# Gates that travel with the scattered rows, plain sums at the end, and early loads four in flight ahead of the last landing

## The chip, the cores and the metric

The kernel runs on one core of a Trainium2 chip. The metric is the device time of one execution in microseconds (us). Data lie in an on-chip memory of 128 partitions; TensorE multiplies matrices into its accumulator banks, VectorE, ScalarE and GpSimd work element by element, and SyncE only issues transfers. Each engine has its own instruction stream, and they meet at semaphores.

## The reference

The input is `x`, 8 rows of 512 tokens with 128 features. Four layers follow one another: causal attention with 16 heads, a mixture of experts, a block of linear attention and a gated MLP, and the same mixture of experts again. What the change touches is the mixture:

```python
xn = (x - mu) * jax.lax.rsqrt(var + LN_EPS) * gamma + beta
probs = jax.nn.softmax(xn @ Wr + br, axis=-1)          # 8 experts
scores, idx = jax.lax.top_k(probs, K)                  # K = 2
full = relu(xn @ W1_e + b1_e) @ W2_e + b2_e            # for each expert e
c = jnp.einsum('ef,efh->eh', jax.nn.relu(b1), W2) + b2
c_total = c.sum(axis=0)
output = jnp.sum(scores[..., None] * (sel_full - c_sel + c_total), axis=2)
return residual + output
```

So a token gets, from each of its two experts, that expert's output plus a constant of the expert, times the token's gate (its score) for it.

## The kernel before

**Layout.** `x_sb` holds the residual stream, eight rows of four tiles of 128 tokens. A mixture has four steps. *Route* (`Route`, once per row of 512 tokens): layer norm without gamma and beta, logits, the two best experts, and for every token and choice a slot in a DRAM array `xg` in which each expert has a region. GpSimd then scatters the normalised rows with an indirect DMA, eight of 128 rows for a row of tokens. Such a row has `W` = 130 floats: 128 features, the token's number and the lower of its two expert ids. *Plan*: the number of blocks of 256 rows of each expert; the ends of the regions are padded from `fill`. *Expert blocks* (`Experts`), 36 in the first mixture and 35 in the second. *Combine*: a token's two results lie in two halves of a DRAM array `yg`, that of the expert with the lower id in the first ("early") and the other in the second ("late"), so that two plain loads and two adds per row finish the mixture.

**One expert block.** SyncE loads 256 rows (`f_x_xb`), TensorE transposes them, VectorE makes `f_x_xbT` (gamma and beta, line 1126), TensorE multiplies by W1 (line 1090), ScalarE makes four relus (line 1111), TensorE multiplies by W2 (line 1100), VectorE adds the expert's constant `moe_const` for each of the block's two tiles (`f_x_yb`, line 1146), and GpSimd scatters each tile to `yg` (line 1158). The destination comes from `finish`: `f_x_second` is 4096 where this expert isn't the token's lower one (line 1132), `f_x_this_to` adds the token's number (line 1137), a cast makes `f_x_to` (line 1143). `f_x_to` and `f_x_yb` have one buffer for each tile of a block, so the cast waits until the scatter of the same tile in the block before has landed. VectorE's order per block is `finish` up to `this_to`, `prepare` of the next block (copy of the two tags, line 1122, and `xbT`), then cast and add for each tile. TensorE starts the next block's W1 products when `xbT` is there.

**Gates.** `dve_gates`, six small VectorE operations per row, orders a token's two gates by expert id and keeps them in `gates`. In the MLP stage it stands behind the slots (line 674) and ahead of the normalisation of the next row (line 406); the last row's stands behind the plan. In attention it stands at one place inside each row, in the first mixture's last row behind the plan.

**Combine.** `dve_early` and `dve_late` make four products and adds per row, one for each tile of 128x128 (lines 758 and 767). In the second mixture early rows land in `z_sb` and late rows in `act_h`, and ScalarE stores each finished row to the output. There are eight buffers for late rows (`ring` = 8). `sp_work` orders SyncE's loads at the end: the stores of all experts but the last have landed, early rows 0 to 3, the last stores have landed, early rows 4 to 7, eight late rows. In the first mixture `ring` is 2: two early and two late rows are loaded at once, VectorE adds early rows 0 and 1 right after the blocks, and the other six rows are combined inside the linear attention, two rows ahead of the row that it works on.

**Linear attention and MLP.** The linear attention runs over eight rows and within a row over eight steps of four heads; VectorE works down a list per step, in which `dve_early` stands at step 3 and `dve_late` at step 4. In the MLP stage the route of the second mixture is interleaved with the rows: x add and statistics of row b − 1, the places and slots of row b − 2, normalisation and selection of row b − 1. GpSimd computes a power for the norm of a row (line 367), then scatters the row before it in two halves of four (line 703).

## Time and profile before

| what | us |
|---|---|
| median of three runs | 1335.34 |
| the three runs | 1331.35, 1335.34, 1336.68 |
| the profiled execution | 1336.18 |
| its span, first to last instruction | 1333.9 |

The mean granted clock of TensorE was 0.958 of full speed. By the timeline the attention runs to 523 us of the span, a transition to 555, the first expert blocks from there to 696, the linear attention to 1019, the MLP to 1162, the second expert blocks from 1168 to 1308, and the end of the last combine to 1333.9. A row of the timeline gives the start in us, the duration in us (of a group of like instructions from the first start to the last end or their sum, with its count behind the x), the engine, the line, the operation with output<-inputs, and in brackets how long the engine had been idle just before and what released it. PEld is TensorE's weight load, which overlaps its products. Names that begin with `f_` belong to the mixture.

### The profile page before, as it was taken

To read this page: it belongs to the slowest core of one execution; us is meant where nothing else is said; L and a number is where in the kernel's file an instruction comes from. 1 tells how busy PE (TensorE), PEld (TensorE's weight loads), DVE (VectorE), ACT (ScalarE), POOL (GpSimd) and SP (SyncE) were. 2 spreads that over 40 slices of the span, in tenths; PEclk is the share of its full clock that TensorE was granted. 3 is DMA by queue.
4 is the path that set the end of the run, shared out by engine and by line. 5 is a ranking of instruction groups with operands and counts; after the bars stand their busy time and mean duration, and the time that the engine had idled before them with its cause. 6 is when DMAs were issued, how large, how long until landed. Compare 5 with 4: busy or idle time off the path is not lost. (4 is left out here: it accounts for less than half of the span.)

```text
span 1333.9 us, 26704 instructions
## 1 busy us (share of the span) xinstructions
PE 1201.3 (90%) x7787; PEld 913.0 (68%) x7787; DVE 923.5 (69%) x3634; ACT 829.8 (62%) x2478; POOL 507.8 (38%) x619
## 2 busy tenths in 40 slices
PE   6999999999999998699975999999996988199991
PEld 4666676666666665499964777777774656189991
DVE  6788888888888875444446888888873676344446
ACT  5898888888989885244432565565555666044440
POOL 2111334142414232545442343443432366635452
PEclk9999999999999999799997999999997999599996
DMA  9100000000000000222222000000000011222226
GB/s 291 53 2 1 12 7 11 7 13 6 17 5 13 7 11 3 77 72 72 69 78 72 9 9 9 9 1 1 1 1 1 13 39 39 74 61 71 70 74 203
DMA packets 54443, 52.90 MB, mean 40 GB/s; under 512 B 7341, under 2 KB 43098, under 8 KB 54330
## 3 DMA queue, kind: packets, MB, share of 16 engines
q1 hardware_dynamic: 36320, 29.39, 7.7%
q0 software_dynamic: 8928, 17.84, 4.0%
q10 hardware_dynamic: 9082, 4.33, 1.1%
q8 instruction: 51, 0.84, 0.3%
q14 instruction: 62, 0.51, 0.1%
HBM read 29.48 MB, written 22.05 MB: 39 GB/s over the span
## 5 line engine op out<-in xcount | busy, mean ns | idle before, releaser
L1462 ACT ACTIVATE prob<-prob,negmax 128x256 f32<-128x256 f32 (+3 forms) x512 | 283.2, 556 | 37.5 <-DVE negmax L1556 37.4
L1556 DVE CUSTOM_DVE_ANT_0 prob<-bank,mask 128x256 f32<-128x256 f32 (+3 forms) x512 | 224.6, 481 | 32.9 <-PE bank L1272 31.2
L1640 POOL TENSOR_TENSOR Vs<-Vh_sb,rinv 128x512 f32<-128x512 f32 x64 | 66.7, 1042 | 355.9 <-DVE rinv L1534 355.9
L1158 POOL DMA_INDIRECT expert_out<-f_x_yb,f_x_to x142 | 139.4, 981 | 155.3 <-DVE f_x_yb L1146 130.8
L1284 PE MATMUL bank<-prob,Vs 128*64 128x512 f32 (+3 forms) x1024 | 153.6, 442 | 2.9 <-POOL Vs L1640 2.8
L703 POOL DMA_INDIRECT expert_in<-f_xn,f_slot x128 | 126.5, 988 | 48.9 <-issue 30.9
L1090 PE MATMUL bank<-f_x_xbT,W_sb 128*128 128x256 f32 x568 | 138.1, 387 | 1.5 <-DVE f_x_xbT L1126 1.5
L1111 ACT ACTIVATE f_x_hid<-bank,cols 128x256 f32<-128x256 f32 x144 | 63.8, 474 | 91.7 <-PE bank L1090 91.7
L1090 PEld LDWEIGHTS bank<-f_x_xbT,W_sb 128*128 128x128 f32 x568 | 104.6, 194 | 14.5 <-DVE f_x_xbT L1126 2.5
L1284 PEld LDWEIGHTS bank<-prob,Vs 128*64 128x64 f32 x1024 | 64.1, 137 | 72.8 <-issue 62.9
L1111 ACT ACTIVATE prob<-bank,cols 128x256 f32<-128x256 f32 x140 | 62.1, 474 | 82.1 <-PE bank L1090 82.1
L1143 DVE CAST f_x_to<-f_x_this_to 128x1 int32<-128x1 f32 x142 | 21.3, 150 | 116.1 <-DMA expert_out<-f_x_yb,f_x_to 115.9
L1462 ACT ACTIVATION_READ_ACCUMULATOR prob<-prob,negmax 128x1 f32 x512 | 97.6, 191 | 0.0
L1851 ACT ACTIVATE yT_hi<-bank 128x512 fp32r<-128x512 f32 x64 | 38.3, 598 | 90.1 <-PE bank L1778 90.1
L1983 DVE SCALAR_TENSOR_TENSOR z_sb<-bank,ro,z_sb 128x128 f32<-128x128 f32 x256 | 88.3, 345 | 6.4 <-POOL ro L1917 2.9
L1272 PE MATMUL bank<-Q_hi,K_hi 64*128 64x256 f32 (+3 forms) x512 | 89.5, 345 | 2.3 <-DVE K_lo L1524 2.3
L1272 PE MATMUL bank<-Q_lo,K_hi 64*128 64x256 f32 (+3 forms) x512 | 83.2, 320 | 0.0
L1272 PE MATMUL bank<-Q_hi,K_lo 64*128 64x256 f32 (+3 forms) x512 | 82.7, 319 | 0.0
L1858 ACT ACTIVATE junk<-bank 128x128 f32<-128x128 f32 x256 | 68.7, 274 | 16.8 <-PE bank L460 4.8
L1272 PEld LDWEIGHTS bank<-Q_hi,K_hi 64*128 64x128 f32 x512 | 48.6, 186 | 42.9 <-issue 39.8
L458 PE MATMUL bank<-WVO_hi,yT_hi 128*128 128x256 f32 x256 | 74.5, 291 | 2.4 <-DVE z_sb L1983 2.4
L460 PE MATMUL bank<-WVO_hi,yT_lo 128*128 128x256 f32 x256 | 72.2, 282 | 0.0
(270 smaller groups left out, 3186.6 us busy)
## 6 DMA issues: line engine op xcount, KB each, us to landing
f_x_xb<-expert_in SPq DMA_DIRECT2D x73, 130.0 KB, 2.2
z_sb<-expert_out SPq DMA_DIRECT2D x20, 256.0 KB, 3.6
expert_out<-f_x_yb,f_x_to POOLq DMA_INDIRECT x142
expert_in<-fill ACTq DMA_DIRECT2D x16, 130.0 KB, 3.0
x_sb<-in_L_attn_a_x_dram SPq DMA_DIRECT2D x8, 256.0 KB, 6.3
W_sb<-in_L_ffn_W_dram SPq DMA_DIRECT2D x1, 2048.0 KB, 9.9
expert_in<-f_xn,f_slot POOLq DMA_INDIRECT x128, 2.4
act_h<-expert_out SPq DMA_DIRECT2D x8, 256.0 KB, 5.7
```

The lines of the kernel that those rows point to most:

```text
L458: nc.tensor.matmul(ps, lhsT_hi, rhs_hi, start=True, stop=False)
L460: return nc.tensor.matmul(ps, lhsT_lo, rhs_hi, start=False, stop=stop)
L703: pool.indirect_dma_start(xg, bass.IndirectOffsetOnAxis(ap=self.slot[:, u, t, k:k + 1], axis=0), self.norm.xn_sb[:, u, t, :], None).then_i ...
L1090: nc.tensor.matmul(self.bankH[c][:, 0:BLK], W1_sb[:, e, c * P:(c + 1) * P], self.xbT[:, :], start=True, stop=True).then_inc(self.up_done[c ...
L1111: nc.scalar.activation(self.hid[:, c, :], self.bankH[c][:, 0:BLK], ACT.Relu, bias=b1_col[:, e * FC + c:e * FC + c + 1]).then_inc(self.hid_ ...
L1158: pool.indirect_dma_start(yg, bass.IndirectOffsetOnAxis(ap=self.to[:, t:t + 1], axis=0), self.yb[:, t, :], None).then_inc(self.stored[t], 16)
L1272: mm = nc.tensor.matmul(score_bank(i, a), left[r, g % 2, tile], right[r, g % 2, 0:width[i]], start=(right is Q_hi and left is K_hi), stop= ...
L1284: mm = nc.tensor.matmul(bankZ[heads, 0:width[i]], Vs[:, g % 2, i, heads], prob[:, g % 2, a, columns(i)], start=(i == 3), stop=(i == 2), sk ...
L1462: nc.scalar.activation(mine, mine, ACT.Exp, scale=-1.0, bias=negmax[:, g % 2, i, a:a + 1], accum_out=rowsum[:, g % 2, i, a:a + 1]).then_in ...
L1556: nc.vector.tensor_tensor_reduce(out=prob[:, g % 2, a, columns(i)], in0=score_bank(i, a), in1=mask[:, T - width[i]:], scale=-1.0, scalar=H ...
L1858: ins = nc.scalar.activation(junk[:, s % 2, m, :], bankO[s % 2 * 2 + m // 2][:, m % 2 * (DB + D):m % 2 * (DB + D) + DB], ACT.Square, accum ...
L1983: nc.vector.scalar_tensor_tensor(out=tile, in0=bankO[s % 2 * 2 + m // 2][:, o:o + D], scalar=ro[:, s % 2, m:m + 1], in1=tile, op0=ALU.mult ...
```

## The change

A scattered row gets four more floats: 128 features, two gates in the order of the scores, the token's number, the lower id, and both ids (`W` = 134). `dve_gates` and `gates` go. In the expert blocks three small operations pick the gate of this expert and the destination, and one add makes `gate_to`, gate and destination side by side. ScalarE makes `gated_const`, the expert's constant times the gate, for both tiles behind its relus; VectorE's add becomes a product of the bank by the gate plus `gated_const`, and it waits for `gated_const` ahead of the first tile. What lies in `yg` is then gated already, so the combine is one plain add of 128x512 for an early row and one for a late row, and semaphores count rows in place of tiles. GpSimd writes a word behind its last scatter (`all_issued`), and VectorE waits for it before the first early add, in both mixtures. SyncE loads the second mixture's early rows 4 to 7 each when the row four before it has landed, all ahead of its wait for the last stores. In the startup two counts become one, and the gates' zeros are not written.

```diff
...
@@ -36,7 +36,8 @@
 BLK = 256
 BT = BLK // P
 MAX_BLOCKS = B * T // BLK
-W = D + 2
+GATE, TOKEN, LOW_ID, IDS = D, D + TOP, D + TOP + 1, D + TOP + 2
+W = IDS + TOP
...
-        spare = sb("spare", [1, 16])
-        gates = sb("gates", [P, (B + 1) * NT, TOP])
+        spare = sb("spare", [1, 17])
...
-            CONSTS = 21
+            CONSTS = 22
...
             def dve_ids(self, dve, b, u):
 
                 self.settle(dve, b, self.TOPID)
-                nc.vector.tensor_copy(self.topidf[:, :, :], self.topid[:, :, :]).then_inc(self.step, 1)
-                nc.vector.tensor_tensor(self.gate[:, :, :], self.top[:, :, 0:TOP],
+                tags = self.norm.xn_sb[:, u, :, :]
+                nc.vector.tensor_copy(tags[:, :, IDS:IDS + TOP], self.topid[:, :, 0:TOP]).then_inc(self.step, 1)
+                nc.vector.tensor_tensor(tags[:, :, GATE:GATE + TOP], self.top[:, :, 0:TOP],
                                         self.rrec[:, :, :].to_broadcast([P, NT, TOP]), ALU.mult).then_inc(self.step, 1)
 
             def dve_is_k(self, dve, b, u):
                 self.settle(dve, b, self.IDS)
-
-                nc.vector.tensor_copy(self.norm.xn_sb[:, u, :, D], token[:, bass.ds(b * NT, NT)]
-                                      ).then_inc(self.tagged, 1)
-                nc.vector.tensor_tensor(self.norm.xn_sb[:, u, :, D + 1], self.topidf[:, :, 0], self.topidf[:, :, 1],
+                tags = self.norm.xn_sb[:, u, :, :]
+                nc.vector.tensor_copy(tags[:, :, TOKEN], token[:, bass.ds(b * NT, NT)]).then_inc(self.tagged, 1)
+                nc.vector.tensor_tensor(tags[:, :, LOW_ID], tags[:, :, IDS], tags[:, :, IDS + 1],
                                         ALU.min).then_inc(self.tagged, 1)
                 for k in range(TOP):
                     nc.vector.tensor_tensor(self.is_k[:, k, :, :],
                                             expert_id[:, :].unsqueeze(1).to_broadcast(self.wide),
-                                            self.topidf[:, :, k:k + 1].to_broadcast(self.wide),
+                                            tags[:, :, IDS + k:IDS + k + 1].to_broadcast(self.wide),
                                             ALU.is_equal).then_inc(self.step, 1)
...
-            def dve_gates(self, dve, b, u):
-
-                first, second = self.topidf[:, :, 0:1], self.topidf[:, :, 1:2]
-                nc.vector.tensor_tensor(self.below[:, 0, :, :], first, second, ALU.is_lt).then_inc(self.gate_step, 1)
-                nc.vector.tensor_tensor(self.below[:, 1, :, :], first, second, ALU.is_gt).then_inc(self.gate_step, 1)
-                dve.wait_ge(self.gate_step, 6 * b + 2)
-                for k, part in enumerate((self.kept_gate, self.turned_gate)):
-                    nc.vector.tensor_tensor(part[:, :, :], self.gate[:, :, :],
-                                            self.below[:, k, :, :].to_broadcast([P, NT, TOP]),
-                                            ALU.mult).then_inc(self.gate_step, 1)
-                dve.wait_ge(self.gate_step, 6 * b + 4)
-                for k in range(TOP):
-                    nc.vector.tensor_tensor(gates[:, b * NT:(b + 1) * NT, k], self.kept_gate[:, :, k],
-                                            self.turned_gate[:, :, 1 - k], ALU.add).then_inc(self.gate_step, 1)
...
                 if b >= self.ring:
-                    sp.wait_ge(self.late_added, (b + 1 - self.ring) * NT)
+                    sp.wait_ge(self.late_added, b + 1 - self.ring)
...
             def dve_early(self, dve, b):
                 self.early_landed(dve, b)
-                for t in range(NT):
-                    tile = x_sb[:, b * NT + t, :]
-                    nc.vector.scalar_tensor_tensor(
-                        out=tile, in0=self.early[:, b * NT + t, :], scalar=gates[:, b * NT + t, 0:1],
-                        in1=tile, op0=ALU.mult, op1=ALU.add).then_inc(self.early_added, 1)
+                row = x_sb[:, b * NT:(b + 1) * NT, :]
+                nc.vector.tensor_tensor(row, row, self.early[:, b * NT:(b + 1) * NT, :],
+                                        ALU.add).then_inc(self.early_added, 1)
 
             def dve_late(self, dve, b):
                 self.late_landed(dve, b)
-                dve.wait_ge(self.early_added, (b + 1) * NT)
-                for t in range(NT):
-                    tile = x_sb[:, b * NT + t, :]
-                    nc.vector.scalar_tensor_tensor(
-                        out=tile, in0=self.late[b % self.ring][:, t, :], scalar=gates[:, b * NT + t, 1:2],
-                        in1=tile, op0=ALU.mult, op1=ALU.add).then_inc(self.late_added, 1)
+                dve.wait_ge(self.early_added, b + 1)
+                row = x_sb[:, b * NT:(b + 1) * NT, :]
+                nc.vector.tensor_tensor(row, row, self.late[b % self.ring], ALU.add).then_inc(self.late_added, 1)
...
@@ -1070,9 +1047,10 @@
                 ahead = min(combine.ring, AHEAD_ROWS)
                 for b in range(ahead):
                     combine.load_early(sp, b)
+                for b in range(ahead, combine.ring):
+                    combine.early_landed(sp, b - ahead)
+                    combine.load_early(sp, b)
                 stores_landed(end16)
-                for b in range(ahead, combine.ring):
-                    combine.load_early(sp, b)
                 for b in range(combine.ring):
                     combine.load_late(sp, b)
 
@@ -1111,6 +1089,12 @@
                         nc.scalar.activation(self.hid[:, c, :], self.bankH[c][:, 0:BLK], ACT.Relu,
                                              bias=b1_col[:, e * FC + c:e * FC + c + 1]
                                              ).then_inc(self.hid_ready[c], 1)
+                    act.wait_ge(self.gate_to_ready, k + 1)
+                    for t in range(BT):
+                        act.wait_ge(self.y_ready[t], k)
+                        ins = nc.scalar.activation(self.gated_const[:, t, :], moe_const[:, e, :], ACT.Copy,
+                                                   scale=self.gate_to[:, t, 0:1])
+                    ins.then_inc(self.const_ready, 1)
 
                 self.each_block(act, n, relu)
 
@@ -1118,8 +1102,8 @@
                 def prepare(k, k16):
 
                     dve.wait_ge(self.loaded, k16 + 16)
-                    dve.wait_ge(self.this_to_ready, k)
-                    nc.vector.tensor_copy(self.meta[:, :, :], self.xb[:, :, D:D + 2]).then_inc(self.meta_ready, 1)
+                    dve.wait_ge(self.gate_to_ready, k)
+                    nc.vector.tensor_copy(self.meta[:, :, :], self.xb[:, :, D:]).then_inc(self.meta_ready, 1)
                     for c in range(FC):
                         dve.wait_ge(self.up_done[c], k)
                     dve.wait_ge(self.transposed, k + 1)
...
                 def finish(e, row, k, k16):
 
                     dve.wait_ge(self.meta_ready, k + 1)
-                    nc.vector.tensor_scalar(self.second[:, :], self.meta[:, :, 1], float(e), float(B * T),
-                                            ALU.not_equal, ALU.mult).then_inc(self.second_known, 1)
-                    dve.wait_ge(self.second_known, k + 1)
+                    gate, low_id, first_id = self.meta[:, :, 0:TOP], self.meta[:, :, LOW_ID - D], self.meta[:, :, IDS - D]
+                    nc.vector.tensor_scalar(self.part[:, :, 1], low_id, float(e), float(B * T),
+                                            ALU.not_equal, ALU.mult)
+                    nc.vector.scalar_tensor_tensor(out=self.part[:, :, 0], in0=first_id, scalar=float(e),
+                                                   in1=gate[:, :, 0], op0=ALU.is_equal,
+                                                   op1=ALU.mult)
+                    nc.vector.scalar_tensor_tensor(out=gate[:, :, 1], in0=first_id, scalar=float(e),
+                                                   in1=gate[:, :, 1], op0=ALU.not_equal,
+                                                   op1=ALU.mult).then_inc(self.parts_known, 1)
+                    dve.wait_ge(self.parts_known, k + 1)
                     for t in range(BT):
-                        dve.wait_ge(self.to_ready[t], k)
-                    nc.vector.tensor_tensor(self.this_to[:, :], self.second[:, :], self.meta[:, :, 0],
-                                            ALU.add).then_inc(self.this_to_ready, 1)
+                        dve.wait_ge(self.y_ready[t], k)
+                    nc.vector.tensor_tensor(self.gate_to[:, :, :], self.part[:, :, :],
+                                            self.meta[:, :, 1:3], ALU.add).then_inc(self.gate_to_ready, 1)
                     prepare(k + 1, k16 + 16)
-                    dve.wait_ge(self.this_to_ready, k + 1)
+                    dve.wait_ge(self.gate_to_ready, k + 1)
                     for t in range(BT):
                         dve.wait_ge(self.stored[t], k16 + (PRIMED - START))
                         nc.vector.tensor_copy(self.to[:, t:t + 1],
-                                              self.this_to[:, t:t + 1]).then_inc(self.to_ready[t], 1)
+                                              self.gate_to[:, t, 1:2]).then_inc(self.to_ready[t], 1)
+                        if t == 0:
+                            dve.wait_ge(self.const_ready, k + 1)
                         dve.wait_ge(self.down_done[t], k + 1)
-                        nc.vector.tensor_tensor(self.yb[:, t, :], self.bankY[t][:, 0:D],
-                                                moe_const[:, e, :], ALU.add).then_inc(self.y_ready[t], 1)
+                        nc.vector.scalar_tensor_tensor(
+                            out=self.yb[:, t, :], in0=self.bankY[t][:, 0:D], scalar=self.gate_to[:, t, 0:1],
+                            in1=self.gated_const[:, t, :], op0=ALU.mult, op1=ALU.add).then_inc(self.y_ready[t], 1)
...
                 _, end16 = self.each_block(pool, n, store)
+                nc.gpsimd.memset(spare[:, 16:17], 0.0).then_inc(self.all_issued, 1)
                 for t in range(BT):
...
-                                if g == ROUTE_RANK:
-                                    route.dve_gates(dve, b - 1, 1 - u)
...
-                    route.dve_gates(dve, B - 1, 1)
                     experts.dve_work(dve, counts)
+                    dve.wait_ge(experts.all_issued, 1)
                     for b in range(2):
                         combine.dve_early(dve, b)
...
-                            if b < LAST:
-                                route.dve_gates(dve, b, slot_of(b))
...
-                        route.dve_gates(dve, LAST, slot_of(LAST))
                         experts.dve_work(dve, counts)
+                        dve.wait_ge(experts.all_issued, 1)
                         for b in range(B):
                             combine.dve_early(dve, b)
...
```

## Rows read from the trace of the kernel before

**Rows 1.** the page's first part: busy us (share of the span) and count, by engine
```profile
PE 1201.3 (90%) x7787; PEld 913.0 (68%) x7787; DVE 923.5 (69%) x3634; ACT 829.8 (62%) x2478; POOL 507.8 (38%) x619
```

**Rows 2.** timeline, 1270 to 1334: start, us, engine, line, operation, [idle <- releaser]
```profile
1285.10 0.28 DVE L1146 TENSOR_TENSOR f_x_yb<-bank,moe_const 128x128 f32<-128x128 f32 x1
...
1286.17 0.55 DVE L1126 TENSOR_SCALAR f_x_xbT<-bank,cols 128x256 f32<-128x256 f32 x1
1286.20 0.96 POOL L1158 DMA_INDIRECT expert_out<-f_x_yb,f_x_to  x1 [1.14 <-DVE f_x_yb L1146]
...
1286.99 1.60 PEld L1090 LDWEIGHTS bank<-f_x_xbT,W_sb 128*128 128x128 f32 x8
1287.10 1.89 PE L1090 MATMUL bank<-f_x_xbT,W_sb 128*128 128x256 f32 x8
1287.73 1.77 ACT L1111 ACTIVATE f_x_hid<-bank,cols 128x256 f32<-128x256 f32 x4 [1.97 <-PE bank L1090]
...
1293.56 0.96 POOL L1158 DMA_INDIRECT expert_out<-f_x_yb,f_x_to  x1 [1.15 <-DVE f_x_yb L1146]
...
1298.30 1.89 PE L1090 MATMUL bank<-f_x_xbT,W_sb 128*128 128x256 f32 x8
```

**Rows 3.** source view of line 1983: durations in ns, least/median/most
```profile
L1983 DVE SCALAR_TENSOR_TENSOR z_sb<-bank,ro,z_sb x256: 319/343/353, 735.8 to 1016.8; 128x128 f32<-128x128 f32 x128
```

**Rows 4.** timeline of the MLP stage, 1078.5 to 1093.4 us
```profile
1081.33 1.26 ACT L2133 ACTIVATE m_xn<-z_sb,mlp_rstd 128x128 f32<-128x128 f32 x4
...
1083.25 0.16 DVE L679 TENSOR_TENSOR f_below<-f_topidf 128x4 f32<-128x4 f32 x1
...
1083.95 1.31 DVE L406 TENSOR_SCALAR f_xn<-x_sb,f_mv,f_power 128x128 f32<-128x128 f32 x4
```

**Rows 5.** timeline, 628 to 690 us
```profile
655.66 0.98 POOL L1158 DMA_INDIRECT expert_out<-f_x_yb,f_x_to  x1 [2.43 <-DVE f_x_yb L1146]
```

**Rows 6.** timeline of GpSimd alone, 1010 to 1180 us
```profile
1095.74 1.67 POOL L367 TENSOR_TENSOR f_power<-f_power,half 128x8 f32<-128x8 f32 x1
...
1140.11 1.67 POOL L367 TENSOR_TENSOR f_power<-f_power,half 128x8 f32<-128x8 f32 x1 [2.12 <-DVE f_power L362]
```

**Rows 7.** timeline, 524 to 556 us
```profile
553.90 1.22 DVE L939 TENSOR_TENSOR WVO_lo<-z_sb,WVO_hi 128x1024 fp32r<-128x1024 f32 x1
```

**Rows 8.** timeline, 676 to 722 us
```profile
695.94 1.07 POOL L1158 DMA_INDIRECT expert_out<-f_x_yb,f_x_to  x1 [0.84 <-DVE f_x_yb L1146]
...
700.94 1.14 DVE L767 SCALAR_TENSOR_TENSOR x_sb<-x_sb,gates 128x128 f32<-128x128 f32 x4 [3.71 <-DMA x_sb<-expert_out]
...
721.14 0.50 PE L458 MATMUL bank<-G_hi,b_xnT_hi 128*128 128x512 f32 x1 [1.49 <-DVE AT_sb L1968]
```

**Rows 9.** timeline of TensorE alone, 755 to 785 us
```profile
772.50 0.50 PE L458 MATMUL bank<-G_hi,b_xnT_hi 128*128 128x512 f32 x1 [0.23 <-DVE G_lo L1950]
```

**Rows 10.** timeline, 1296 to 1312 us
```profile
1302.32 1.77 SPq L729 DMA_DIRECT2D z_sb<-expert_out  x4
...
1308.18 4.02 DVE L758 SCALAR_TENSOR_TENSOR x_sb<-z_sb,gates,x_sb 128x128 f32<-128x128 f32 x15
...
1310.19 3.11 POOL L1158 DMA_INDIRECT expert_out<-f_x_yb,f_x_to  x1 [0.30 <-issue]
```

**Rows 11.** chain of waits, 1290 to 1334: start, us, what stood on it
```profile
1293.56 2.47 DMA expert_out<-f_x_yb,f_x_to
...
1303.42 4.21 DMA expert_out<-f_x_yb,f_x_to
...
1310.19 4.38 DMA expert_out<-f_x_yb,f_x_to
```

**Rows 12.** table by windows: start:end us, busy us (count) by engine, clock, DMA, GB/s
```profile
1320.00:1322.00 2.00, 0.00 (x0) 0.00 (x0) 2.00 (x9) 0.00 (x0) 0.00 (x0) 0.50 1.05 354
```

**Rows 13.** timeline, 1270 to 1334, its end
```profile
1317.36 4.29 DVE L758 SCALAR_TENSOR_TENSOR x_sb<-z_sb,gates,x_sb 128x128 f32<-128x128 f32 x16 [4.90 <-DMA z_sb<-expert_out]
1321.57 8.49 DVE L767 SCALAR_TENSOR_TENSOR x_sb<-act_h,gates,x_sb 128x128 f32<-128x128 f32 x32
```

More of the change, by code:

```diff
@@ L158, in __init__ @@
                 self.heads = [sem("s_heads_" + w, at) for w in "QKVO"]
-                self.small, self.fill = sem("s_small", at), sem("s_fill", at)
+                self.small = sem("s_small", at)
                 self.const = sem("s_const", at)
@@ L954, in __init__ @@
                 self.xb = sb(name + "_x_xb", [P, BT, W], at=at)
[L955 to L957 removed]
+                self.part = sb(name + "_x_part", [P, BT, 2], at=at)
+                self.meta = sb(name + "_x_meta", [P, BT, W - D], at=at)
+                self.gate_to = sb(name + "_x_gate_to", [P, BT, 2], at=at)
+                self.gated_const = (sb(name + "_x_gated_const", [P, BT, D], at=at) if gated_const is None
+                                    else gated_const)
                 self.to = sb(name + "_x_to", [P, BT], i32, at=at)
```

39 lines of the change are left out of this document (16 added, 23 removed).

## The prediction

> **What bounds the kernel now.** I read the page first: its busy times say which engine to suspect, TensorE being busy for nine tenths of the span [rows 1]. That is an average over stages, so each stage that the change touches was read in the timeline of its own stretch: the reader is to look there at the bracket behind a row, which says how long the engine had idled and for whom. The chain of waits gave the end of the kernel, where transfers stand in place of TensorE, and a table by windows the rate they reach.
>
> In the expert loops two rounds run abreast. TensorE takes 3.73 us a block ((1298.30 − 1287.10) / 3). The second tile's store takes 1.10 us from the start of VectorE's add to GpSimd's issue (1285.10 to 1286.20), then the landing, the cast and the next add: 3.68 us a round ((1293.56 − 1286.20) / 2) [rows 2]. So the store round has .05 us a block to spare. In the MLP stage GpSimd and VectorE feed one another while TensorE waits. In linear attention TensorE is the bound, with some waits for VectorE.
>
> **Expert loops: +2.4 us (0 to +7).** The biased add out of PSUM becomes a product and add. Its like from PSUM has a median of 343 ns [rows 3], the add .28 [rows 2]: +.06 on the store round, which goes to 3.74 against TensorE's 3.73. That is .01 × 71 blocks = .7. Two more small operations (a like one takes .16 [rows 4]), a meta copy three times as wide and a wider sum make xbT later; I take .25, against .38 between xbT's end (1286.17 + .55 = 1286.72) and TensorE's start at 1287.10, and .27 to the weight load at 1286.99 [rows 2]. That shifts the phase; it is no charge per block, since the store round doesn't pass through TensorE while both have the same period. The two new products on ScalarE come behind its four activations, which end at 1287.73 + 1.77 = 1289.50; four 128x128 there take 1.26, so two .63 [rows 2, 4]. ScalarE is then busy 2.4 of 3.73, and the products should be ready about .14 before the first tile's add by my count. What the round loses is its reserve: a hold such as GpSimd's 2.43 us of idle, some 1.3 above the usual 1.10, was made good at .05 a block [rows 5] and will now stay. I take one such hold over both loops, and .4 for the rest: .7 + 1.3 + .4 = 2.4. Nothing is the low end, as TensorE may hide all of it; the high end is +.1 a block, 71 × .1 = 7.
>
> **MLP: −2.0 us (−.7 to −4.9).** The six gate operations stand between slot and normalisation, from 1083.25 to 1083.95: .70, for seven rows, 4.9 at most [rows 4]. But VectorE's freed time counts only where GpSimd waits for it. Its power for one row starts at 1095.74 without any idle before, so there VectorE's gain goes into waiting for GpSimd; before the last it had idled 2.12 for VectorE, and there the .70 is whole [rows 6]. For the other six (4.2) I take a third, 1.3, because GpSimd's scatters and powers already fill those rows.
>
> **Linear attention: −2.2 us (0 to −5.4).** A row's four adds (1.14) become one of 128x512; a 128x1024 of two SBUF inputs takes 1.22, so half, .61, is taken [rows 7, 8]. The adds of the first two rows are on the path: they come behind the loads at 700.94, and TensorE later still waits 1.49 for VectorE at 721.14 [rows 8]. 2 × .53 = 1.06 is possible, .8 taken. The new wait before the early adds holds only VectorE, with the early adds of two rows behind it: GpSimd's last issue starts at 695.94 and takes 1.07, and two adds of .61 end by 698.3, ahead of 700.94 [rows 8]; once they are later than that it costs the difference. In the six later rows TensorE waits .23 for VectorE behind an early add [rows 9]: 6 × .23 = 1.4. The high gain is 12 adds × .45 = 5.4.
>
> **Tail: −5.0 us (−2.5 to −8).** Early rows 4 to 7 no longer follow the last landing: each is issued when the row four before it has landed. VectorE now waits for GpSimd's last issue, so no adds run beside it. That issue took 3.11 beside the adds, against .96 in the loop, but the same issue beside adds in the first expert stage took 1.07 [rows 2, 8, 10]. Of 2.15 I take 1.5 (0 to 2.15). From the last landing, 1310.19 + 4.38 = 1314.57, to the end at 1333.9 it is 19.3 [rows 11]. Of this 20 rows of 262 kB, 5.24 MB, at 354 GB/s take 14.8 [rows 12]. Without four of them it is 4.19 MB, 11.8: −3.0. VectorE's 48 adds there take 4.29 + 8.49 [rows 13], after the change 8 × .61 = 4.9 for the late ones, so that it no longer paces the output: −.5 more. SP has nothing queued behind its new waits but the waits for the stores and the late loads; if an early row lands after the last store, the late loads go that much later.
>
> Here two rules of the Trainium skill bear. The row shows 3.11 beside adds with two SBUF inputs, and .96 without. "GPSIMD Engine Reference", section "1. Specifications", says that GpSimd shares its SBUF interfaces with VectorE and contends with such instructions; by it alone the term would be −2.15 in place of −1.5. The row of 1.07 doesn't agree, so the sum keeps 1.5.
>
> A store landed in 2.47 in the loop, and in 4.21 when the four early loads had just gone out at 1302.32 [rows 11, 10]. "DMA: Bandwidth & Descriptors", section "Queues, rings and completion order", says that a DMA engine takes its queues in turn, a packet at a time. By that rule four more early loads in flight would lengthen the last landings: it speaks against this change, and the trace agrees so far.
>
> **At nothing.** In attention the gates' operations lie beside TensorE's rows, which bound it; after the plans they lie beside GpSimd's and ScalarE's transfers of padding, .7 if that cover goes. Wider scatter rows (134 for 130 floats) move 3% more. Waits by rows and the folded startup counts change no work on a path.
>
> **Sum.** +2.4 − 2.0 − 2.2 − 5.0 = −6.8 against the profiled run's 1336.18 (span 1333.9): 1329.4. The median, 1335.34, lies .84 lower, so I predict 1328.5. A measurement can tell about .5%, 6.7 us, from no change.
>
> **Rivals.**
> A: the loops cost only the .7, GpSimd gives more back in the MLP (−3.6), linear and tail as above: −10, 1325.3. For it speaks that TensorE's period hides a hold; against it GpSimd's start without idle at 1095.74.
> B: the transfers are hidden anyway. With eight early rows in flight the last stores land as late as before, and the tail gives 2.5; the loops take 3.5 as a second hold stays: +3.5 − 2.0 − 2.2 − 2.5 = −3.2, 1332.1. The landing of 4.21 speaks for it; the 1.07 says that the 1.5 was never sure. The case that nothing is won (1335) is its far end.
> C, slower: the store round becomes the bound in every block. If the new small operations or ScalarE's products come between a landing and the next issue, .23 more makes the round 3.97, .24 over TensorE's 3.73: 71 × .24 = 17, less 9.2 for the rest, +7.8: 1343. From 3.86 a block it is no longer faster, from 3.95 it is slower by .5%. Against it: in program order the second tile's add waits for a landing that is later than these operations; for it: only .14 of reserve before the first.
>
> **Chances.** The forecast .45, with a range of its own of 1326 to 1331; A .22; B .26; C .07. The forecast's own range straddles 1328.7, the bound for faster: of its .45 I put .27 below. Faster .27 + .22 = .49; same .18 + .26 = .44; slower .07. From 1323.5 to 1335.5 it holds the forecast, most of A, and B; what is left out is C and the far ends of A and B.
>
> **What would show it.** Blocks of 3.73 to 3.75 in both loops, with GpSimd idle about 1.15 before stores; first-tile adds that don't wait for ScalarE. No operation between slots and normalisation in the MLP. Adds of about .6 for a row. In the tail a last store issued in about 1.0, z_sb loads that end before the last landing, and about 15.8 us from it to the end. It is wrong if a block takes over 3.8, if a row's add takes 1.1, or if the last landing is later than now.

## The result and the profile after

The changed kernel takes 1337.82 us in the median of 20 runs, the kernel before 1334.67: a ratio of 1.0024 (95% interval 1.0014 to 1.0033), 3.2 us more. 1328.5 was predicted, with a range from 1323.5 to 1335.5; the measured time is outside it. The difference is clear of noise, and smaller than the .5% that the prediction took as the least that can be told from no change. The profiled execution took 1337.79, with a span of 1334.7.

So little moved because two large amounts cancel. TensorE executes the same sequence in both kernels, so the two traces can be laid side by side mark by mark; the differences (after less before, in us) are worked out from the starts in the two timelines:

```
stretch                                             predicted   these two traces
start to the first expert block                          0          -2.6
first expert loop, first to last W1 product           }            +6.4
second expert loop, the same                          } +2.4       +7.0
first loop's last W1 product to the linear attention  }            -1.0
linear attention                                      } -2.2       -1.0
MLP, to the last row's power                            -2.0       -3.9
last scatter of rows to the first block, second           0        -1.0
last W1 product to the end                              -5.0       -3.0
all stretches (the span)                                -6.8       +0.9
```

The two profiled executions lie 1.6 apart (1337.79 and 1336.18), and that of the kernel before was 1.5 above its median; together that is the 3.1 us between the medians. The first and the seventh line are spread between executions: over the fourteen profiles of this study the first block starts between 556.1 and 558.7, and the seventh step takes 7.3 to 9.6, with no order by kernel.

The page's first part and the table by windows, over the two expert loops of the kernel after:

```profile
PE 1214.4 (91%) x7787; PEld 915.9 (69%) x7787; DVE 916.2 (69%) x3584; ACT 877.6 (66%) x2620; POOL 504.9 (38%) x620
```

```profile
556.14:692.43 136.29, 136.10 (x884) 119.80 (x885) 65.11 (x338) 83.36 (x204) 63.58 (x66) 0.98 0.24 66
1166.41:1306.25 139.84, 139.46 (x911) 123.69 (x911) 66.68 (x348) 85.96 (x210) 64.93 (x68) 0.98 0.23 66
```

The stretches are 136.3 and 139.8 us for 34 and 35 steps from block to block (the first mixture has 35 blocks and the second 36, not the other way round as the section on the kernel before has it). That is 4.01 and 4.00 a step with the slow first block in it; the median block takes 3.96 and 3.89, where [rows 2] have 3.73. TensorE looks busy throughout, but its busy time is modelled; it is not the bound. That is seen in one round of the second tile's store, in the timeline of the kernel after (the landing of a store is here the time from the start of GpSimd's issue to the cast of VectorE that waits for it):

```profile
1276.47 0.44 PE L1062 MATMUL bank<-ident,f_x_xb 128*128 128x128 f32 x2
...
1276.74 0.34 DVE L1139 SCALAR_TENSOR_TENSOR f_x_yb<-bank,f_x_gate_to,f_x_gated_const 128x128 f32<-128x128 f32 x1
...
1277.08 0.17 DVE L1117 TENSOR_SCALAR f_x_part<-f_x_meta 128x2 f32<-128x2 f32 x1
1277.15 0.15 DVE L1119 SCALAR_TENSOR_TENSOR f_x_part<-f_x_meta 128x2 f32<-128x2 f32 x1
1277.23 0.16 DVE L1122 SCALAR_TENSOR_TENSOR f_x_meta<-f_x_meta 128x2 f32<-128x2 f32 x1
1277.42 0.16 DVE L1128 TENSOR_TENSOR f_x_gate_to<-f_x_part,f_x_meta 128x4 f32<-128x4 f32 x1
...
1277.68 0.17 DVE L1106 COPY f_x_meta<-f_x_xb 128x12 f32<-128x12 f32 x1
1277.89 0.96 POOL L1152 DMA_INDIRECT expert_out<-f_x_yb,f_x_to  x1 [0.93 <-DVE f_x_yb L1139]
1277.98 0.54 DVE L1110 TENSOR_SCALAR f_x_xbT<-bank,cols 128x256 f32<-128x256 f32 x1
1278.12 0.37 SPq L1026 DMA_DIRECT2D f_x_xb<-expert_in  x1
...
1278.57 2.00 PE L1068 MATMUL bank<-f_x_xbT,W_sb 128*128 128x256 f32 x8
...
1280.69 0.15 DVE L1134 CAST f_x_to<-f_x_gate_to 128x1 int32<-128x1 f32 x1 [1.85 <-DMA expert_out<-f_x_yb,f_x_to]
...
1280.76 0.34 DVE L1139 SCALAR_TENSOR_TENSOR f_x_yb<-bank,f_x_gate_to,f_x_gated_const 128x128 f32<-128x128 f32 x1
...
1281.92 0.96 POOL L1152 DMA_INDIRECT expert_out<-f_x_yb,f_x_to  x1 [1.31 <-DVE f_x_yb L1139]
```

```profile
1277.89 2.77 DMA expert_out<-f_x_yb,f_x_to
...
1281.92 2.59 DMA expert_out<-f_x_yb,f_x_to
...
1289.65 2.58 DMA expert_out<-f_x_yb,f_x_to
...
1297.44 3.01 DMA expert_out<-f_x_yb,f_x_to
```

In the first fence, the add has become the product and add (.34 for .28), and starts 1.15 ahead of GpSimd's store; before it was 1.10. Behind it stand four small operations where there were two, so the copy of the tags ends at 1277.85, and SyncE's load of the next block goes out at 1278.12, .23 behind the store at 1277.89. Then VectorE stands 1.85 idle at the cast, until that store has landed. The second fence, the chain of waits, counts to the end of the transfer, .03 ahead of the cast; it has 2.58 to 2.77 there, and 3.01 once, where [rows 11] has 2.47. One round is 2.80 to the cast, .07 to the add and 1.16 to the next store, and that is 4.03 from 1277.89 to 1281.92. TensorE has done the block's transposes by 1276.91, more than 1 us before `xbT` starts, and begins its W1 products at 1278.57, .05 behind the end of `xbT` (.06 in the median of both loops; [rows 2] have .38): it waits for VectorE's list, and that list waits for the landing. ScalarE's two products take .69 and nobody waits for them.

In the MLP stage GpSimd waited for the slots at the first scatter of a row in the kernel before:

```profile
1084.20 1.04 POOL L703 DMA_INDIRECT expert_in<-f_xn,f_slot  x1 [1.18 <-DVE f_slot L674]
```

In the kernel after it waits there for the normalisation, and the power for the last row starts 2.1 us earlier, with .82 of idle ahead of it for the 2.12 of [rows 6]:

```profile
1085.24 1.09 POOL L681 DMA_INDIRECT expert_in<-f_xn,f_slot  x1 [1.04 <-DVE f_xn L405]
...
1137.98 1.67 POOL L366 TENSOR_TENSOR f_power<-f_power,half 128x8 f32<-128x8 f32 x1 [0.82 <-DVE f_power L361]
```

At the end of the kernel, in the timeline:

```profile
1306.17 6.09 SPq L707 DMA_DIRECT2D z_sb<-expert_out  x8
...
1310.60 0.96 POOL L1152 DMA_INDIRECT expert_out<-f_x_yb,f_x_to  x1 [2.31 <-DVE f_x_yb L1139]
...
1312.98 0.96 POOL L1152 DMA_INDIRECT expert_out<-f_x_yb,f_x_to  x1 [1.42 <-DVE f_x_yb L1139]
...
1315.71 0.96 POOL L1152 DMA_INDIRECT expert_out<-f_x_yb,f_x_to  x1 [1.78 <-DVE f_x_yb L1139]
...
1316.79 4.91 DVE L735 TENSOR_TENSOR x_sb<-x_sb,z_sb 128x512 f32<-128x512 f32 x8 [1.90 <-POOL spare L1156]
1317.99 3.64 SPq L715 DMA_DIRECT2D act_h<-expert_out  x8
1321.62 1.28 DVE L742 TENSOR_TENSOR x_sb<-x_sb,act_h 128x512 f32<-128x512 f32 x2
```

The eight early loads go out from 1306.17 on. The stores beside them wait longer for their landings: 1.4 to 2.3 of idle before each issue, and 9.5 us from the last W1 product to the last store where it was 7.8. Behind that the gain is as forecast: the last issue takes .96 for 3.11 [rows 10], the late loads begin 2.3 behind it in place of 6.2, and an add for a whole row takes .61 (4.91 / 8).

### The profile page after: what moved, and what is told of

It reads as the page before. It is cut to its first block and busy times, and to the rows that moved or that the text cites. A ratio compares the mean times of both kernels' runs of the same rounds, so it can differ in the third digit from the quotient of the medians.

```text
span 1334.7 us, 26945 instructions
## 1 busy us (share of the span) xinstructions
PE 1214.4 (91%) x7787; PEld 915.9 (69%) x7787; DVE 916.2 (69%) x3584; ACT 877.6 (66%) x2620; POOL 504.9 (38%) x620
## 5 line engine op out<-in xcount | busy, mean ns | idle before, releaser
L1152 POOL DMA_INDIRECT expert_out<-f_x_yb,f_x_to x142 | 136.7, 963 | 169.2 <-DVE f_x_yb L1139 164.9
L1068 PE MATMUL bank<-f_x_xbT,W_sb 128*128 128x256 f32 x568 | 143.5, 397 | 1.9 <-DVE f_x_xbT L1110 1.5
L1134 DVE CAST f_x_to<-f_x_gate_to 128x1 int32<-128x1 f32 x142 | 21.1, 149 | 123.3 <-DMA expert_out<-f_x_yb,f_x_to 123.3
```

Of the source, the lines that this page charges most:

```text
L1068: nc.tensor.matmul(self.bankH[c][:, 0:BLK], W1_sb[:, e, c * P:(c + 1) * P], self.xbT[:, :], start=True, stop=True).then_inc(self.up_done[c ...
L1152: pool.indirect_dma_start(yg, bass.IndirectOffsetOnAxis(ap=self.to[:, t:t + 1], axis=0), self.yb[:, t, :], None).then_inc(self.stored[t], 16)
```

## The experiments

Theory L: the second tile's store sets the block, and its landing is long because the next block's load is issued behind it, by as much as VectorE's list ahead of the copy of the tags has grown. Rivals: W, the wider rows make the transfers longer; G, the product and add makes the round longer; V, VectorE's longer list itself does. All medians below stand beside runs of the kernel before on the same chip.

**Wider rows alone**, on the kernel before:

```diff
-W = D + 2
+W = D + 6
...
```

> The kernel before with rows of 134 floats in place of 130; the four added floats are zeros that nobody reads. Theory L (in the changed kernel the second tile's store lands later because the next block's load is issued later behind it, by the operations that VectorE gained ahead of it): blocks stay at 3.73 to 3.75 us in both loops, the store lands in about 2.5, and the time is that of before or up to 2 us less, since the step from the last scatter to the first block was .9 to 1.0 shorter in both mixtures with the wider rows. Theory W (the wider rows themselves lengthen transfers): landings of 2.65 to 2.75, blocks of 3.85 to 4.0, 8 to 14 us more.

Ratio .9999 (.9986 to 1.0011). Blocks 3.73, the second store lands in 2.56. W falls. My guess in it that wider rows shorten the step from the last scatter to the first block falls too: that took 8.80 and 9.31.

**Two more small operations**, on the kernel before:

```diff
...
+                    for k2 in range(2):
+                        nc.vector.tensor_scalar(self.idle[:, :, k2], self.meta[:, :, k2], float(e), float(B * T),
+                                                ALU.not_equal, ALU.mult)
                     nc.vector.tensor_scalar(self.second[:, :], self.meta[:, :, 1], float(e), float(B * T),
```

> The kernel before with two more small VectorE operations (128x2, into a tile that nobody reads) ahead of the one that finds the second half, and nothing else. Theory L: the load is issued about .22 to .27 behind the second store in place of .12, the store lands in about 2.65 to 2.7 in place of 2.5, the round goes from 3.68 to about 3.85, and the time rises by 5 to 10 us. Theory W: nothing, since the rows are as before; blocks of 3.73, within 1 us of before. A third, G (only the product and add in place of the add lengthens the round): nothing either.

Ratio 1.0083 (1.0050 to 1.0116): two operations of .16 cost 9.9 us between the medians (6.7 to 15.5 by the interval). The load is issued .26 behind the store, the store lands in 2.76, blocks take 3.92 and 3.93. Add to issue stays 1.10 and cast to add .07, so nothing but the landing has grown in the round. G can't explain it.

**No product and add**, on the changed kernel:

```diff
-                        nc.vector.scalar_tensor_tensor(
-                            out=self.yb[:, t, :], in0=self.bankY[t][:, 0:D], scalar=self.gate_to[:, t, 0:1],
-                            in1=self.gated_const[:, t, :], op0=ALU.mult, op1=ALU.add).then_inc(self.y_ready[t], 1)
+                        nc.vector.tensor_tensor(self.yb[:, t, :], self.bankY[t][:, 0:D],
+                                                self.gate_to[:, t, 0:1].to_broadcast([P, D]), ALU.mult).then_inc(self.y_ready[t], 1)
```

> The changed kernel with the expert's result times the gate alone, as one product of a bank and a broadcast gate; the add of the gated constant is left out (ScalarE still makes it), so rows and routes of the second mixture differ a little. It measures what the product and add costs the round against an operation with one tensor input from the on-chip memory: with theory L .06 less from add to issue (1.10 in place of 1.16), blocks some .06 shorter, so 3.85 to 3.92 and 3 to 5 us less than the changed kernel; with theory G, which puts the whole of the loss there, blocks of 3.73 to 3.75.

Add to issue fell to 1.10 as expected, but blocks take 4.01 and 3.97, more than with it: the store goes out earlier, so the load is .26 behind it, and it lands in 2.81. G falls as the cause of the whole loss, and the miss of theory L's number (3.85 to 3.92) has L's own reason. (One second-mixture block more came with the other values, so the time, 1346.0 in one run, isn't compared.)

**Tags first**, on the changed kernel: the copy for the next block moves ahead of the small operations, into a buffer of its own.

```diff
...
                 def finish(e, row, k, k16):
-                    dve.wait_ge(self.meta_ready, k + 1)
+                    dve.wait_ge(self.xbT_ready, k + 1)
+                    dve.wait_ge(self.to_ready[0], k)
+                    take_meta(k + 1, k16 + 16)
...
-                    prepare(k + 1, k16 + 16)
+                    prepare(k + 1)
+                    move_meta(k + 1)
...
```

> The changed kernel with a second buffer for a block's tags: VectorE copies the next block's tags first of all in a block, ahead of the operations that pick gate and destination, so the next load is issued some .4 us earlier, ahead of the second store; one more copy of 128x12 moves them on behind xbT. Theory L: the second store lands in 2.2 to 2.5, blocks fall to 3.73 to 3.80, and the time is 1323 to 1328, faster than both kernels. Theory W: landings stay at 2.65 or more, blocks at 3.9 to 4.0, the time within 2 us of the changed kernel's 1337.8.

Ratio .9973 (.9955 to .9990), 3.5 us under the kernel before. In the timeline VectorE has one operation more and the load goes out at 1243.02, ahead of the store at 1243.08, which lands by 1245.54:

```profile
1242.38 0.17 DVE L1106 COPY f_x_next_meta<-f_x_xb 128x12 f32<-128x12 f32 x1
...
1243.02 7.84 SPq L1027 DMA_DIRECT2D f_x_xb<-expert_in  x3
...
1243.08 0.95 POOL L1168 DMA_INDIRECT expert_out<-f_x_yb,f_x_to  x1 [0.71 <-issue]
...
1245.54 0.15 DVE L1150 CAST f_x_to<-f_x_gate_to 128x1 int32<-128x1 f32 x1 [1.36 <-DMA expert_out<-f_x_yb,f_x_to]
...
1246.77 0.95 POOL L1168 DMA_INDIRECT expert_out<-f_x_yb,f_x_to  x1 [0.82 <-DVE f_x_yb L1155]
```

Median landings are 2.46 and median blocks 3.73: V falls too, as the list is longer and the block shorter. The 1323 to 1328 was not reached: from 1266.8 on the last eight blocks of the second loop take 4.0 to 4.4. After a store that was held at 1261.23 (GpSimd had idled 2.42 ahead of it) GpSimd issues both stores back to back, and the loop stays in that order; what held that store isn't shown:

```profile
1265.54 0.95 POOL L1168 DMA_INDIRECT expert_out<-f_x_yb,f_x_to  x1 [2.09 <-DVE f_x_yb L1155]
...
1266.80 0.96 POOL L1168 DMA_INDIRECT expert_out<-f_x_yb,f_x_to  x1 [0.31 <-issue]
...
1268.19 0.15 DVE L1150 CAST f_x_to<-f_x_gate_to 128x1 int32<-128x1 f32 x1 [1.61 <-DMA expert_out<-f_x_yb,f_x_to]
...
1269.45 0.96 POOL L1168 DMA_INDIRECT expert_out<-f_x_yb,f_x_to  x1 [1.70 <-DVE f_x_yb L1155]
...
1270.71 0.95 POOL L1168 DMA_INDIRECT expert_out<-f_x_yb,f_x_to  x1 [0.30 <-issue]
```

Here it is the first tile's store that comes .1 to .5 ahead of the load, and lands in 2.65 (1265.54 to 1268.19).

**A later load alone**, on the kernel before, twice. First two register moves on SyncE ahead of the load:

> The kernel before with two register moves on SyncE ahead of each block load and nothing else, so the load goes out about .13 us later and no other engine has more to do. Theory L: the load is issued .18 to .2 behind the second store in place of .06, that store lands in about 2.7 in place of 2.5, blocks take 3.85 to 3.92, 8 to 13 us more than before. A rival, V (it is VectorE's longer list itself that delays the next add, whatever the load does): blocks stay at 3.73 and the time within 1 us of before.

Ratio 1.0006 (.9989 to 1.0023), blocks 3.73; the trace shows no move there (SyncE has 656 instructions in both traces) and the load goes out as before, .12 behind the store. The moves were not in the executed program, and the run says only that this kernel is as fast as before. Then two increments of a semaphore:

```diff
                     sp.wait_ge(self.meta_ready, k)
+                    for n in range(2):
+                        sp.sem_inc(s_seen, 1)
                     sp.dma_start(self.xb[:, :, :], xg[bass.ds(row, BLK), :].rearrange("(t p) d -> p t d", p=P)
```

> The kernel before with two increments of a semaphore that nobody waits for on SyncE ahead of each block load, since the two register moves of the earlier run left no instruction behind (its load went out as before). Theory L: the load goes out about .14 us later, .18 to .2 behind the second store; that store lands in about 2.7, blocks take 3.85 to 3.92, 8 to 13 us more than before, though VectorE's list is that of before. Theory V (VectorE's longer list itself): blocks stay at 3.73, within 1 us of before.

Ratio 1.0021 (1.0006 to 1.0037), 3.3 us. VectorE's list is untouched, and SyncE has one semaphore instruction more ahead of each load. The load is .19 behind the store, the store lands in 2.64, its round takes 3.81 in the median (3.71 before) and the median block 3.75 and 3.78:

```profile
1254.42 0.54 DVE L1128 TENSOR_SCALAR f_x_xbT<-bank,cols 128x256 f32<-128x256 f32 x1
1254.42 0.96 POOL L1160 DMA_INDIRECT expert_out<-f_x_yb,f_x_to  x1 [1.20 <-DVE f_x_yb L1148]
1254.61 4.22 SPq L1051 DMA_DIRECT2D f_x_xb<-expert_in  x2
...
1257.10 0.15 DVE L1145 CAST f_x_to<-f_x_this_to 128x1 int32<-128x1 f32 x1 [1.88 <-DMA expert_out<-f_x_yb,f_x_to]
...
1258.27 0.96 POOL L1160 DMA_INDIRECT expert_out<-f_x_yb,f_x_to  x1 [1.27 <-DVE f_x_yb L1148]
```

V falls again, by the landing and the blocks more than by the time (.8 to 4.9 us by the interval). The amount expected was too large: .07 of delay came of the .14, and .10 more of landing eats the .05 of reserve first.

The kernels lie near one curve. Seven of them, medians over the second stores of both loops, from the traces: how far the load is issued behind the store, the last packets of the load and of the store after the store's issue, and the landing up to the cast:

```
kernel                      load behind  load's last  store's last  landing
tags first (changed)           -.08         1.84          2.08        2.46
before, tags first              .08         1.95          2.12        2.50
before                          .11         2.00          2.16        2.54
before, later load              .19         2.12          2.25        2.64
after                           .20         2.19          2.35        2.73
before, two operations          .26         2.21          2.37        2.76
after, no product and add       .26         2.28          2.43        2.81
```

Block by block the store's last packet follows the load's by .16 in the median of each row with the load behind the store, and by .27 in the row with the load ahead. From the second row to the last the load is issued .18 later, and the store lands .31 later. The same is seen over all fourteen traces together: the second stores land in 2.28 in the median where the load is .25 to .6 ahead, in 2.48 within .05 of it, in 2.54 at .10 to .12 behind, in 2.68 at .18 to .22 and in 2.81 at .26 to .30. So what delays the load delays the landing, by more than the delay itself. The delay doesn't fix it exactly, as the rows at .19 and .20 differ by .09, and where on the way the load holds the store isn't shown.

**Tags first, on the kernel before**, with the same edit as above:

> The kernel before with the tags copied first into a second buffer, as in the earlier experiment on the changed kernel. Theory L: the load goes out earlier and the store lands in about 2.4, but TensorE's 3.73 already bound the loop, so blocks stay at 3.73 and the time within 2 us of before, unless a hold moves the loop to its slower order of 4.1 a block. If the early copy were worth something by itself, it would be 3 us or more less.

Ratio .9988 (.9976 to 1.0001): blocks 3.73, landing 2.50. As expected it gains nothing there that can be told from no change.

**The six operations put back** in the changed kernel's MLP stage:

```diff
...
+                            if b < LAST:
+                                route.dve_six(dve, b, slot_of(b))
```

> The changed kernel with six small VectorE operations of the old gates' shapes and waits put back where they stood in the MLP stage, for seven rows; their results are read by nobody. By the predicted term (GpSimd fills the rows, so only a third of six rows counts) they cost 2.0 us. By the trace of the changed kernel (each row .6 to .7 shorter) they cost 4 to 5 us, so about 6 to 8 more than the kernel before, and the first scatter of a row waits again for its slots by about 1 us.

The stage takes 120.0 to the last power (114.9 in the kernel after, 118.9 in that before), and GpSimd waits for the slots again, in its own timeline:

```profile
1090.05 1.03 POOL L703 DMA_INDIRECT expert_in<-f_xn,f_slot  x1 [1.18 <-DVE f_slot L674]
...
1104.21 1.03 POOL L703 DMA_INDIRECT expert_in<-f_xn,f_slot  x1 [1.04 <-DVE f_slot L674]
```

So the operations cost 4 to 5 us of the stage, as the trace said. The ratio, 1.0069 (1.0044 to 1.0093), is 9 us over the kernel before (10.6 between the medians), more than the 6 to 8 expected; its profile lost 1 to 2 us each in parts that the edit doesn't touch (the second loop took 141.8 for 139.8), and why is open.

**Early rows 4 to 7 behind the last landing**, on the changed kernel:

```diff
-                for b in range(ahead, combine.ring):
-                    combine.early_landed(sp, b - ahead)
-                    combine.load_early(sp, b)
                 stores_landed(end16)
+                for b in range(ahead, combine.ring):
+                    combine.load_early(sp, b)
```

> The changed kernel with early rows 4 to 7 loaded behind the last landing as before, all else as changed. Rival B (the early loads in flight hold the last stores): from the last block's first product to the last store it takes 7.4 to 8 us in place of 9.5, the transfers behind it take 3.0 longer, and the end comes within 1.5 us of the changed kernel's. If the early loads cost the stores nothing, that stretch stays at 9.5 and the time rises by 3 us.

From the last W1 product to the last store 8.0 (9.5 with the loads ahead), then 21.0 to the end (19.0): 29.0 against 28.5. What the loads win behind the last store, 2.0, they cost ahead of it by 1.5. The time, at a ratio of 1.0070 (1.0053 to 1.0087), is more than that explains: its profile lost 2 to 3 us each in parts that the edit doesn't touch, and why is open.

**No wait for the last issue**, on the changed kernel, in both mixtures:

```diff
-                        dve.wait_ge(experts.all_issued, 1)
```

> The changed kernel without VectorE's wait for the last scatter's issue, in both mixtures, so that the early adds run as soon as their rows have landed. If the adds slow GpSimd's last issue, that issue takes 1.5 to 3 us in place of .96 and the last landing is later by .5 to 2; if the 3.11 in the kernel before was no cost of the adds, it takes about 1.0 and nothing moves.

In the timeline eight plain adds run beside it, and the issue takes 1.00:

```profile
1317.28 4.89 DVE L735 TENSOR_TENSOR x_sb<-x_sb,z_sb 128x512 f32<-128x512 f32 x8
1318.39 1.00 POOL L1152 DMA_INDIRECT expert_out<-f_x_yb,f_x_to  x1 [0.30 <-issue]
```

In the first mixture it took 1.22. The wait is worth at most .3 with plain adds; the time, 1339.1 in one run, tells nothing. Two more kernels with the old adds show an issue that was held and one that wasn't, wider rows and register moves, in that order:

```profile
1311.16 4.28 DVE L760 SCALAR_TENSOR_TENSOR x_sb<-z_sb,gates,x_sb 128x128 f32<-128x128 f32 x16
...
1313.17 3.10 POOL L1160 DMA_INDIRECT expert_out<-f_x_yb,f_x_to  x1 [0.30 <-issue]
```

```profile
1308.64 4.28 DVE L758 SCALAR_TENSOR_TENSOR x_sb<-z_sb,gates,x_sb 128x128 f32<-128x128 f32 x16
1309.54 1.06 POOL L1161 DMA_INDIRECT expert_out<-f_x_yb,f_x_to  x1 [0.34 <-issue]
```

The same sixteen adds held an issue that began 2.0 us after their start for 3.10, until .83 after their end, while one that began .9 after it took 1.06.

**Together**: tags first, and early rows 4 to 7 once the last scatter is issued.

```diff
...
-                for b in range(ahead, combine.ring):
-                    combine.early_landed(sp, b - ahead)
-                    combine.load_early(sp, b)
+                if ahead < combine.ring:
+                    sp.wait_ge(self.all_issued, 1)
+                for b in range(ahead, combine.ring):
+                    combine.load_early(sp, b)
                 stores_landed(end16)
...
```

> The changed kernel with the tags copied first into a second buffer, as in the experiment before, and with early rows 4 to 7 loaded once GpSimd has issued its last scatter, in place of each behind the landing of the row four before it. Theory L with rival B: blocks of 3.73 as long as no hold comes (one moved the loop of the earlier run to 4.1), 7.4 to 8.5 us from the last block's first product to the last store in place of 11.0, and the time 6 to 10 us less than the kernel before. If either is wrong, no better than the earlier run's 3.5 us less.

Ratio .9963 (.9947 to .9980), 5.2 us less, where 6 to 10 were expected; 7.4 from the last W1 product to the last store. Seven blocks of the first loop and four of the second took 3.84 to 4.41 behind a store that was held, 4.0 us more than at 3.73. Without VectorE's wait for the issue as well:

> The changed kernel with the tags copied first, early rows 4 to 7 loaded once the last scatter is issued, and without VectorE's wait for that issue. By the runs so far (1331.2 for the same with the wait, .4% under before; the issue took 1.0 to 1.2 beside the plain adds) it comes .3 to .6% under the kernel before, and the last issue takes under 1.3 us. If the plain adds hold GpSimd as the products and adds did, that issue takes about 3 and the version loses 1 to 2 us on the one with the wait.

Ratio .9961 (.9946 to .9977), 1329.2 us: .4% under the kernel before, clear of noise, and no different from the one with the wait. The last issue took 1.23 and 1.22.

## Why the prediction was wrong

**Expert loops, +2.4: this step failed.** It measured +13.5. The two bounds of a block, 3.68 and 3.73, and the reserve of .05 were read rightly. The copy of the tags came .14 later (it ended .98 behind the start of the add in the median before, and 1.12 after), not .25. The error is the sentence that this "shifts the phase; it is no charge per block, since the store round doesn't pass through TensorE while both have the same period". The two had not the same period any more: the load waits for that copy, and the store's landing moves with the load. I priced the landing as fixed. It grew by .19 (2.54 to 2.73), and with +.06 from the product and add the round went to 3.9 to 4.0. The upper end, +.1 a block, was half of the .19 that came; so the range left the result out.

**The rival that decided** was C in its place and its price (3.97 forecast, 3.89 and 3.96 in the median), but not its mechanism: nothing came between a landing and the next issue, and ScalarE's products were in time. That the price is so near is luck. C had .07 because program order spoke against it, and program order doesn't show what two transfers do to one another. Its own bounds held: 13.5 over 71 blocks is 3.92 a block, between 3.86, from which the kernel is no longer faster, and 3.95, from which it is slower by .5%, and .24% is what came. Of the signs of being wrong, two came: blocks over 3.8, and a last landing later than before (1317.9 for 1314.6).

**MLP, −2.0: right mechanism, too small.** −3.9 in these traces, and 120.0 against 114.9 us with the operations put back and without. GpSimd's power without idle at one row was no sign that GpSimd bounds the stage, since its first scatter of a row waited for slots (1.18 at 1084.20). A full .70 for most of the seven rows comes nearer than the third that was taken.

**Linear, −2.2: mostly not shown.** −2.0 in these traces, but the six kernels with old adds take 302.0 to 304.3 for the stage itself and the eight with plain adds 302.2 to 302.4, so the means differ by .5, and three of the six are as fast as those with plain adds. An add for a row took .61 as predicted.

**Tail, −5.0:** −3.0. Behind the last store 23.7 became 19.0, −4.7, and of that 2.15 is the issue that no longer takes 3.11, though four of the five other kernels with the old adds had none of it to lose: they take 21.7 to 21.9 behind the last store. So that part is met in two of six traces alone, and beside the other four 2.8 is left of the 4.7. Ahead of it the stores came 1.7 later: rival B's mechanism, though not its weight. The five traces with the loads ahead take 8.3 to 11.0 from the last W1 product to the last store, the six of the kernels with the old order and old adds 7.2 to 8.5. Three stores with early loads in flight landed in 3.8 to 4.4.

Of the two pages: by "DMA: Bandwidth & Descriptors", section "Queues, rings and completion order", of the Trainium skill a DMA engine takes its queues in turn. The trace agrees as far as it goes, in the tail (landings of 3.8 to 4.4) and, what the prediction didn't ask, in every block: there the store's last packet comes .16 behind the load's. By "GPSIMD Engine Reference", section "1. Specifications", of the Trainium skill GpSimd contends with VectorE instructions that have two inputs in on-chip memory. The trace agrees in two of six kernels with the old adds (3.1), and doesn't in the others, nor with the plain adds, which have two such inputs as well. What decides it stays open.

Averaged over the traces that share a version of a stage, the stretches add up to +7.9 (loops +13.5, linear attention with the step ahead of it −.4, MLP −3.3, tail −1.9), and in the two traces here to +0.9 with all stretches. The measured +3.2 lies between, and single profiles don't settle it better.

## What to carry to other kernels

Where a loop has two periods .05 apart, look at everything that moves a transfer's issue, not only at what stands in the round: a load that waits for a small copy is moved by each small operation ahead of that copy, and here .14 us of it made the store's landing .22 longer and the median block .19. Copy out first what releases the next load. Loads that were issued early beside the last stores were paid for by those stores. When they were let go at the last store's issue the stores came sooner (7.4 and 8.5 us from the last W1 product), but that stretch and the rest together took 26.9 and 28.8, within the 26.9 to 30.3 of the five traces with the loads ahead; that it is better isn't shown.

## What was not expected of the hardware

Two VectorE operations of .16 us cost 9.9 us over 71 blocks, through a transfer. With the tags first this loop of stores and loads had two orders: after one held store it ran at 3.8 to 4.5 us a block in place of 3.73, for three to eight blocks. In two kernels an issue on GpSimd that began 2.0 us after the start of sixteen VectorE adds took 3.1 us and ended .8 after them; in the four where it began .9 to 1.5 after their start it took about 1.
